# Four-bit stages of a transformer kernel: next batch's quantising and layer norm spread over the four tiles of a batch

### Which function is being tuned?

```python
def _layernorm(x, axis=-1, eps=1e-05):
    m = jnp.mean(x, axis=axis, keepdims=True)
    v = jnp.var(x, axis=axis, keepdims=True)
    return (x - m) / jnp.sqrt(v + eps)

def fp4_quant_dequant(x):
    shape = x.shape
    xb = x.reshape(shape[:-1] + (shape[-1] // BLOCK, BLOCK))      # BLOCK = 16
    scale = jnp.max(jnp.abs(xb), axis=-1, keepdims=True) / 6.0
    scale = jnp.maximum(scale, jnp.float32(1e-12))
    xn = xb / scale
    idx = jnp.searchsorted(_MID, jnp.abs(xn))
    q = _GRID[idx] * jnp.sign(xn) * scale
    return q.reshape(shape)

gate = fp4_linear(x, w_gate)      # 256 -> 704; both operands go through fp4_quant_dequant
y = fp4_linear(x, w_up)           # 256 -> 704
h = jax.nn.silu(gate) * y
return fp4_linear(h, w_down)      # 704 -> 256
```

### What was edited?

On VectorE `x_amax`, `x_nscale` and `x_inv` of a batch are done in tile 3 of two batches ahead instead of tile 0, `x_unit` stays in tile 0 but ahead of the maximum of h, the two rounding passes are cut into halves of two tiles of x each, in tiles 1 and 2, and the layer norm's statistics are taken in tiles 3 (first half, three batches ahead) and 0 (second half), the variance in tile 1, the shift in tile 2. On ScalarE `x_abs` moves from tile 1 to 0 and `normalise` from tile 3 to 2. On GpSimd `xv` is done in pairs in tiles 1 and 2, and `ln_gpsimd` in tile 1. Since the statistics reach three batches ahead, the hardware loops on all engines are one batch shorter; the last hunk, of TensorE, has only that.

```diff
@@ -1534,9 +1534,9 @@
                     xT_lo(g + 1, (t + 1) % TT)
                 if not (first and t == 0):
                     h_abs(g - 1, 1 - q)
-                if t == 1 and left:
+                if t == 0 and left:
                     x_abs(b + 1)
-                if t == 3 and left >= 2:
+                if t == 2 and left >= 2:
                     normalise(b + 2)
 
             nc.scalar.activation(bias_t[:, 0:1], ident[:, 0:1], ACT.Silu).then_inc(S["table"], 1)
@@ -1552,11 +1552,11 @@
             xT_lo(0, 0)
             normalise(1)
             for t in range(TT):
-                step(0, t, True, 2)
-            with act.Fori(1, NBATCH - 2) as b:
+                step(0, t, True, 3)
+            with act.Fori(1, NBATCH - 3) as b:
                 for t in range(TT):
-                    step(b, t, False, 2)
-            for left in (1, 0):
+                    step(b, t, False, 3)
+            for left in (2, 1, 0):
                 for t in range(TT):
                     step(NBATCH - 1 - left, t, False, left)
             end = TT * NBATCH
@@ -1576,7 +1576,7 @@
                 if first:
                     pool.wait_ge(S["x0q"], t + 1)
                 else:
-                    pool.wait_ge(S["xq"], b)
+                    pool.wait_ge(S["xq"], 2 * (b - 1) + t // 2 + 1)
                     pool.wait_ge(S["xT_ps"], TT * (b - 1) + t + 1)
                 dequantise(nc.gpsimd, F_.xv[:, t, :], F_.xn[:, t, :],
                            F_.x_nscale[:, t * XB // TT:(t + 1) * XB // TT]).then_inc(S["xv"], 1)
@@ -1592,22 +1592,22 @@
                 g = TT * b + t
                 if not (first and t == 0):
                     hv(g - 1, 1 - t % 2, first and t < 3)
-                if t == 2 and left >= 2:
+                if t in (1, 2) and left:
+                    for slot in range(2 * t - 2, 2 * t):
+                        xv(b + 1, slot)
+                if t == 1 and left >= 2:
                     ln_gpsimd(pool, S, b + 2)
-                if t == 1 and left:
-                    for slot in range(TT):
-                        xv(b + 1, slot)
 
             ln_gpsimd(pool, S, 0)
             for t in range(TT):
                 xv(0, t, first=True)
             ln_gpsimd(pool, S, 1)
             for t in range(TT):
-                step(0, t, True, 2)
-            with pool.Fori(1, NBATCH - 2) as b:
+                step(0, t, True, 3)
+            with pool.Fori(1, NBATCH - 3) as b:
                 for t in range(TT):
-                    step(b, t, False, 2)
-            for left in (1, 0):
+                    step(b, t, False, 3)
+            for left in (2, 1, 0):
                 for t in range(TT):
                     step(NBATCH - 1 - left, t, False, left)
             hv(TT * NBATCH - 1, 1)
@@ -1652,13 +1652,32 @@
                 dve.wait_ge(S["x_inv"], b)
                 unit(xn, F_.x_inv, S["x_unit"])
 
-            def x_more(b):
+            def x_half(half):
+                return slice(half * TT * D // 2, (half + 1) * TT * D // 2)
+
+            def x_more(b, half):
                 dve.wait_ge(S["x_abs"], b)
-                round_(xn, x_size, ALU.add, S["x_more"])
-
-            def x_less(b):
-                dve.wait_ge(S["x_more"], b)
-                round_(xn, x_size, ALU.subtract, S["xq"])
+                round_(xn[:, x_half(half)], x_size[:, x_half(half)], ALU.add, S["x_more"])
+
+            def x_less(b, half):
+                dve.wait_ge(S["x_more"], 2 * (b - 1) + half + 1)
+                round_(xn[:, x_half(half)], x_size[:, x_half(half)], ALU.subtract, S["xq"])
+
+            def stats(b, half):
+                for t in range(2 * half, 2 * half + 2):
+                    last = nc.vector.bn_stats(ln_stats[:, t, :], x[:, b * TT + t, :])
+                if half:
+                    last.then_inc(S["ln_stat"], 1)
+
+            def variance(b):
+                dve.wait_ge(S["ln_stat"], b + 1)
+                if not isinstance(b, int):
+                    nc.vector.tensor_copy(ln_mean[:, :], ln_stats[:, :, 1])
+                for t in range(TT):
+                    last = nc.vector.bn_aggr(ln_mv[:, t, :], ln_stats[:, t, :])
+                last.then_inc(S["ln_mv"], 1)
+                dve.wait_ge(S["ln_mv"], b + 1)
+                nc.vector.tensor_scalar(ln_var[:, :], ln_mv[:, :, 1], EPS, None, ALU.add).then_inc(S["ln_var"], 1)
 
             ln_moments(dve, S, 0)
             shift(0)
@@ -1712,43 +1731,51 @@
                                         ALU.mult).then_inc(S["mult"], 1)
                 if begun:
                     h_more(g - 1, 1 - q)
-                if t == 3 and left >= 2:
+                if t == 0 and left:
+                    x_unit(b + 1)
+                if t in (1, 2) and left:
+                    x_more(b + 1, t - 1)
+                if t == 2 and left >= 2:
                     shift(b + 2)
                 dve.wait_ge(S["mult"], g + 1)
                 amax(F_.h_amax, F_.h[:, q, :], S["h_amax"])
-                if t == 0 and left:
-                    x_amax(b + 1)
-                if t == 1 and left:
-                    x_more(b + 1)
+                if t in (1, 2) and left:
+                    x_less(b + 1, t - 1)
+                if t == 3 and left >= 2:
+                    x_amax(b + 2)
                 dve.wait_ge(S["h_amax"], g + 1)
                 nscale(F_.h_nscale[:, q, :], F_.h_amax, S["h_nscale"])
-                if t == 0 and left:
-                    x_nscale(b + 1)
+                if t == 3 and left >= 2:
+                    x_nscale(b + 2)
                 dve.wait_ge(S["h_nscale"], g + 1)
                 nc.vector.reciprocal(F_.h_inv, F_.h_nscale[:, q, :]).then_inc(S["h_inv"], 1)
-                if t == 0 and left:
-                    x_inv(b + 1)
+                if t == 3 and left >= 2:
+                    x_inv(b + 2)
                 dve.wait_ge(S["h_inv"], g + 1)
                 unit(F_.h[:, q, :], F_.h_inv, S["h_unit"])
-                if t == 0 and left:
-                    x_unit(b + 1)
                 if begun:
                     h_less(g - 1, 1 - q)
-                if t == 1 and left:
-                    x_less(b + 1)
-                if t == 2 and left >= 2:
-                    ln_moments(dve, S, b + 2)
+                if t == 0 and left >= 2:
+                    stats(b + 2, 1)
+                if t == 1 and left >= 2:
+                    variance(b + 2)
+                if t == 3 and left >= 3:
+                    stats(b + 3, 0)
                 if not (first and t < LAG4):
                     add_y(g - LAG4)
 
             ln_moments(dve, S, 1)
             shift(1)
+            stats(2, 0)
+            x_amax(1)
+            x_nscale(1)
+            x_inv(1)
             for t in range(TT):
-                step(0, t, True, 2)
-            with dve.Fori(1, NBATCH - 2) as b:
+                step(0, t, True, 3)
+            with dve.Fori(1, NBATCH - 3) as b:
                 for t in range(TT):
-                    step(b, t, False, 2)
-            for left in (1, 0):
+                    step(b, t, False, 3)
+            for left in (2, 1, 0):
                 for t in range(TT):
                     step(NBATCH - 1 - left, t, False, left)
             end = TT * NBATCH
...
```

More of the change, by code:

```diff
@@ L1846, in fp4_tensor @@
                     pe.wait_ge(S["raw"], 16 * 4)
-                step(0, t, True, 2)
-            with pe.Fori(1, NBATCH - 2) as b:
+                step(0, t, True, 3)
+            with pe.Fori(1, NBATCH - 3) as b:
                 for t in range(TT):
-                    step(b, t, False, 2)
-            for left in (1, 0):
+                    step(b, t, False, 3)
+            for left in (2, 1, 0):
                 for t in range(TT):
```

### What did one profiled run look like?

One profiled execution on the slowest core, in us unless ns is written; L12 is line 12 of the kernel. 1 busy time (PEld: TensorE's weight loads), 2 busy tenths in 40 slices (PEclk: granted clock), 3 DMA queues, 4 the chain that ended last, 5 costly groups with the idle time before them and its releaser, 6 DMA issues. The chain is left out here.

```text
span 3102.6 us, 48969 instructions
## 1 busy us (share of the span) xinstructions
PE 2782.5 (90%) x16752; PEld 2339.7 (75%) x16752; DVE 2182.2 (70%) x4076; ACT 1795.9 (58%) x3497; POOL 1575.9 (51%) x1444
## 2 busy tenths in 40 slices
PE   7999987399997999997999786999999999996998
PEld 6899876256664888886889565777777777776888
DVE  6533446288885754446887696888888888886886
ACT  3444444177774444543555443788888888884554
POOL 3201147489996421123322497676666766662332
PEclk9999999699998999998999898999999999998999
DMA  5357524644442135742000487322222222201000
GB/s 185 136 206 274 198 77 147 198 111 96 96 94 70 61 150 175 266 153 83 1 0 1 137 294 292 101 69 72 67 67 72 72 72 65 70 25 56 14 20 21
DMA packets 277281, 338.47 MB, mean 109 GB/s; under 512 B 157830, under 2 KB 204166, under 8 KB 270150
## 3 DMA queue, kind: packets, MB, share of 16 engines
q1 hardware_dynamic: 261451, 234.66, 24.8%
q0 software_dynamic: 11520, 95.24, 8.3%
q10 hardware_dynamic: 4091, 5.77, 0.5%
HBM read 219.83 MB, written 115.74 MB: 108 GB/s over the span
## 5 line engine op out<-in xcount | busy, mean ns | idle before, releaser
L152 PE MATMUL psum<-rounded 128*128 128x512 f32 (+3 forms) x1728 | 628.4, 364 | 96.6 <-DVE x L1700 32.7
L2239 POOL TENSOR_TENSOR plain<-plain 128x512 f32<-128x512 f32 x512 | 516.7, 1041 | 248.4 <-DVE plain L2292 248.4
L153 PE MATMUL psum<-rounded 128*128 128x512 f32 (+3 forms) x1728 | 609.5, 353 | 0.0
L154 PE MATMUL psum<-rounded 128*128 128x512 f32 (+3 forms) x1728 | 607.9, 352 | 0.0
L2255 ACT ACTIVATE plain<-psum,plain 128x512 f32<-128x512 f32 x512 | 353.8, 691 | 165.1 <-DVE plain L2282 164.8
L2282 DVE TENSOR_REDUCE plain<-psum 128x1 f32<-128x512 f32 x512 | 351.6, 687 | 137.9 <-PE psum L2333 125.4
L152 PEld LDWEIGHTS psum<-rounded 128*128 128x128 f32 (+1 forms) x1728 | 339.3, 196 | 137.7 <-issue 69.0
L645 DVE TENSOR_TENSOR rounded<-plain,rounded 128x512 fp32r<-128x512 f32 x272 | 194.2, 715 | 350.6 <-ACT rounded L452 345.2
L162 POOL TENSOR_TENSOR plain<-plain 128x256 f32<-128x256 f32 (+2 forms) x131 | 158.6, 1226 | 423.7 <-DVE plain L1632 377.2
L154 PEld LDWEIGHTS psum<-rounded 128*128 128x128 f32 (+1 forms) x1728 | 338.5, 196 | 34.6
L153 PEld LDWEIGHTS psum<-rounded 128*128 128x128 f32 (+1 forms) x1728 | 339.7, 197 | 22.7
(11 more groups left out here) (216 smaller groups left out, 5975.4 us busy)
## 6 DMA issues: line engine op xcount, KB each, us to landing
rounded<-qk_d SPq DMA_DIRECT2D x640, 64.0 KB, 2.0
qk_d<-rounded SPq DMA_DIRECT2D x40, 1024.0 KB, 4.7
rounded<-qk_d SPq DMA_DIRECT2D x256, 128.0 KB, 2.7
qk_d<-rounded SPq DMA_DIRECT2D x64, 256.0 KB
y_sorted<-plain SPq DMA_DIRECT2D x19, 512.0 KB, 4.4
plain<-x_sorted SPq DMA_DIRECT2D x18, 512.0 KB, 12.1
v_d<-rounded SPq DMA_DIRECT2D x32, 256.0 KB, 5.3
rounded<-v_d SPq DMA_DIRECT2D x64, 128.0 KB, 2.5
```

What stands on the lines that cost most here:

```text
L152: nc.tensor.matmul(out_, w_hi, v_hi, start=start, stop=False)
L153: nc.tensor.matmul(out_, w_hi, v_lo, start=False, stop=False)
L154: return nc.tensor.matmul(out_, w_lo, v_hi, start=False, stop=stop)
L2239: nc.gpsimd.tensor_tensor(pr, pr, A.r_sum[:, at:at + 1].to_broadcast([P, SEQ]), ALU.mult).then_inc(S["norm"], 1)
```

### What were the times without the change?

| what | value |
|---|---|
| median of 3 runs | 3102.02 us (3095.48 to 3104.09) |
| profiled execution, its own time | 3104.77 us |
| its span | 3102.6 us |
| busy over the whole span | PE 90%, PEld 75%, DVE 70%, ACT 58%, POOL 51% |
| one round of four tiles in the last stage, 2894.14 to 2926.87 | 32.73 us |
| busy in that round | PE 30.01, PEld 28.97, DVE 27.30, ACT 17.61, POOL 10.38 us |
| granted TensorE clock in that round | 1.00 |

### What was predicted before the run?

VectorE's step plus `hv`, and TensorE's order, bound rounds; `normalise`'s wait in tile 2 makes them 38.5 us, 5.8 more. Twelve add 69 us, remaining batches give back 3, start costs 2: 3170 us, within 3140 to 3200.

### Faster or slower?

The kernel now needs 2.9% more time.

| what | before | after |
|---|---|---|
| median | 3102.01 us | 3191.28 us (3189.37 to 3191.83, 4 runs) |
| ratio to before | | 1.0292, 95% interval 1.0275 to 1.0308 |
| profiled execution's span | 3102.6 us | 3189.6 us |
| one round of four tiles, last stage | 32.73 us | 40.58 us |
| granted TensorE clock in that round | 1.00 | 0.87 |

What follows compares the result with a forecast made beforehand.

Steps and rivals of the forecast that it cites:

- tiles 0, 1 and 3 to 7.6, 7.7 and 8.1 us: Four-bit stage: 4.96 us VectorE step, about 1.1 to 1.6 us next-batch work, some 1.6 us for `hv` and hand-overs per tile.
- spreading alone: Four-bit stage without the moved `normalise`: four tiles take about 31.3 us a round, 1.4 less than before.
- The interval of tile 2 takes 15.1 us: From tile 2's multiply, four links through VectorE, GpSimd, ScalarE and TensorE sum to 15.1 us, making the round 38.5 us.
- multiply of tile 2 to the end of `h_less`: VectorE in tile 2: 4.96 us for the step plus two half passes, about 1.2 us.
- `hv` and two `xv`: GpSimd in tile 2: by width at most 3.7 of the 5.20 us of five, said to be 3.3 us.
- start of `normalise` to the end of `hT_hi`: ScalarE after its wait: 3.1 us, from 2920.85 to 2924.40 less 0.47 idle in the kernel before.
- corrections and up projection to the multiply: TensorE's rests and up projection after `hT_hi`: 2.5 us, as from 2924.40 to 2926.87 in the kernel before.
- The strongest other side: ScalarE gets through tile 3's work despite the wait; spreading saves 12 x 1.4 us, about 3083 us; chance of faster 0.08.
- twelve rounds with such a wait: Six batches in each of two stages run `normalise` so: 12 x 5.8 = 69 us more.
- The 2 us put down for a longer start: The longer start costs about 2 us, against about 3 us the remaining batches give back.

### Why was the prediction right in direction and mechanism and short in size?

The forecast was 3170 us, within 3140 to 3200; measured were 3191.28, 89 us over the kernel before instead of 68.

**What bounded the stage.** The forecast said that VectorE's step and GpSimd's following `hv` set the pace in some tiles and TensorE in others, and that the spread work would bring tiles 0, 1 and 3 to 7.6, 7.7 and 8.1 us. The changed kernel shows 7.73, 7.80 and 7.91. These sums were made up from VectorE's step and `hv` alone, though, and in the changed kernel the wait ahead of the next multiply is for TensorE in two of the three (0.72 us after tile 0, 0.79 us after tile 3), while VectorE runs through tile 1 without idling. That all three came within 0.2 us is in part luck. With `normalise` alone put back in tile 3 the kernel took 3091.03 us, 0.996 of the time before, so the spreading itself is a gain, as claimed, but a smaller one: a round of 32.07 us instead of the 31.3 said for spreading alone (32.73 before). The largest part of the difference is in tile 3, 8.51 us instead of 8.1: there VectorE's maximum of x waits 0.70 us for `normalise`.

**The main cause of the measured slowdown.** ScalarE's `normalise(b + 2)` writes the single buffer `xn` and waits for all four `xv` of batch b + 1. The change puts it in tile 2, while the last two `xv` run on GpSimd in that same tile, behind `hv`, behind `h_less` at the end of VectorE's step. ScalarE idles 9.62 us, everything behind it in its order is late, and TensorE stands 6.91 us ahead of its first correction matmul: the multiplies of tiles 2 and 3 lie 17.14 us apart instead of 7.38. Two runs show it from two sides: `normalise` a tile later gives 3091.03 us, a second `xn` buffer, with `normalise` left in tile 2, gives 3089.81. The other thing moved on ScalarE, `x_abs`, is not the cause: put back alone, it left 3188.96 us.

**The step that failed in size.** "The interval of tile 2 takes 15.1 us" was the term that was too small; it measured 17.14. Link by link:

| link | forecast | measured |
|---|---|---|
| multiply of tile 2 to the end of `h_less` | 6.2 us | 6.41 us |
| `hv` and two `xv` | 3.3 us | 2.54 us |
| start of `normalise` to the end of `hT_hi` | 3.1 us | 3.09 us |
| corrections and up projection to the multiply | 2.5 us | 4.89 us |
| hand-overs | none in this sum | 0.21 us |

The sum was 2.0 us short, some 24 us for twelve rounds; the time was 21 us over the forecast. The last link was taken from a stretch at clock 1.00; after the pause it ran at 0.50. The forecast named this only as a reason for a wide range, though its own 15.1 us held a TensorE pause. With 52 matmuls put into that pause the clock stayed at 1.00, the interval fell to 15.06 us and the time to 3167.84 us, so the clock is 23 us of the loss.

The rest of that link is a reading: the 2.5 us were counted from the start of a silu at 2924.40, but `hT_hi` had ended at 2923.94 and the corrections began at 2924.13, as ScalarE's last copy of `hT_hi` and TensorE's first correction in the kernel before show:

```profile
2923.58 0.36 ACT L1504 ACTIVATE rounded<-psum 96x256 fp32r<-96x256 f32 x1
```

```profile
2924.13 0.39 PE L1808 MATMUL psum<-rounded 128*128 128x512 f32 x1
```

From that correction to the multiply at 2926.87 it is 2.74 us. In the run with the pause filled the link from the end of `hT_hi` took 2.80 us at clock 1.00, so 2.1 of its 4.89 us are the clock and 0.3 us this reading. GpSimd's link came out 0.8 us shorter than said: the 5.20 us it was scaled from held one `hv` of 2.2 us, and `hv` takes 1.38 us here. So the 15.06 us of the run with the filled pause equal the forecast's 15.1 us only because these errors cancel.

By the Trainium skill, TensorE: Matmul & The Clock Gate, part 1 on the clock gate, TensorE's clock is set by how busy it has been recently and is 1.2 GHz after idling. By that rule, the trace agrees: 1.00 in the steady round before, 0.50 after 6.91 us of idling, and 1.00 throughout where the idling was filled.

**The strongest other side** was that ScalarE would get through tile 3's work despite the wait, at about 3083 us. It did not happen: the wait is in ScalarE's own order. The runs with the wait shortened or gone came to 3091.03 and 3089.81 us, 7 to 8 us above that figure. Their rounds of 32.07 us and of 31.8 to 32.4 us, instead of 31.3, account for it: with `normalise` in tile 3 the interval after tile 3 is 8.51 us, and with it in tile 2 and the second buffer the interval after tile 2 is 8.7 to 9.2 us.

**Counting.** The forecast's twelve rounds with such a wait, six in each stage, were right: the first stage shows six intervals of 16.35 to 17.15 us, the second six of 16.37 to 17.21 us, and neither has one in the last two batches, whose first came out at 29.72 instead of 31.37 us. The 2 us put down for a longer start do not show: the first multiply of the first stage comes at 1453.39 us, and came at 1454.72 before.

### What carries over to other kernels?

Moving an instruction to an earlier slot of an in-order engine makes everything behind it wait for its operands too: follow its semaphore back to the last producer, and look in which slot that producer runs after the same change. If the producer ends a long chain of the very step, keep the consumer one slot later or give it a second buffer. And where a forecast has TensorE idle for some microseconds, price the matmuls behind the pause from a row at half clock, not from the steady rows.

### What did the runs show of the hardware that was not expected?

In these traces some instructions of VectorE and GpSimd take longer beside each other. In the kernel before, `hv` of tile 1 started while VectorE did a rounding pass over 1024 elements with two inputs from SBUF, and took 2.23 us; in tile 0, while VectorE was idle for most of it, it took 1.39. Two lines of that kernel's chain of waits (start, us, what), and VectorE's group of two rounding passes, of which the second is the one of 1024 elements:

```profile
2901.57 1.39 POOL plain L162
...
2909.16 2.23 POOL plain L162
```

```profile
2908.11 2.02 DVE L1632 SCALAR_TENSOR_TENSOR plain<-plain 128x704 f32<-128x704 f32 x2
```

In the changed kernel the halved passes stand ahead of `h_less`, and the `hv` that leads the groups of tiles 1 and 2 takes 1.39 and 1.38 us. But the variance has moved to tile 1, beside `hv`: its last instruction on 128x4 elements took 1.18 us on VectorE, against 0.17 us for the same one in the kernel before, and ended when `hv` did, at 2926.00. And GpSimd's power on 128x4 elements, now beside the two rounding passes that VectorE does from 2927.04 to 2928.52, took 1.69 us against 1.01; VectorE's shift waited 0.30 us for it. VectorE's and GpSimd's timelines of the changed kernel:

```profile
2924.82 1.18 DVE L1680 TENSOR_SCALAR ln_var<-ln_mv 128x4 f32<-128x4 f32 x1
2925.91 0.41 DVE L1719 SCALAR_TENSOR_TENSOR x<-psum,x 128x256 f32 x1
```

```profile
2924.59 2.55 POOL L162 TENSOR_TENSOR plain<-plain 128x704 f32<-128x704 f32 x3 [6.29 <-DVE plain L1632]
2927.09 1.69 POOL L140 TENSOR_TENSOR ln_rstd<-ln_var,half_neg 128x4 f32<-128x4 f32 x1
```

The Trainium skill, SBUF — State Buffer, section "Who interferes with whom", states that a VectorE instruction with two SBUF inputs contends with a GpSimd instruction that reads SBUF, and that the port pair the two share is an exclusive lock. The 0.84 us (2.23 less 1.39) of `hv` and the 0.68 us (1.69 less 1.01) of the power are consistent with it. The 1.01 us (1.18 less 0.17) of the variance are of an instruction with one SBUF input, so they are no evidence for that sentence, and their cause is open. No run took any of these overlaps away alone, so their share in the spreading's gain is not settled.
